# Splitting the tile list by token chunk in a fused attention and mixture-of-experts kernel

**Profiler page.** The page is one execution under the profiler, slowest core; times in us unless marked ns, Lnnn a source line. Parts: engine busy times, 40 slices in busy tenths (PEclk is TensorE's granted clock), DMA queues, the critical chain, the costliest instruction groups (busy, mean ns, idle before and its releaser), DMA issues.

```text
span 1685.8 us, 38090 instructions
## 1 busy us (share of the span) xinstructions
PE 1620.1 (96%) x13713; PEld 789.9 (47%) x13714; DVE 1437.2 (85%) x1729; ACT 1267.1 (75%) x2383; POOL 566.4 (34%) x827
## 2 busy tenths in 40 slices
PE   6999999999999999999999999999999999988994
PEld 3633444444444444444444444444444444567883
DVE  5388999999999999999999999999999992476455
ACT  3126888888888888888888888888888887405662
POOL 3121243333333333333333333333333345473221
PEclk9999999999999999999999999999999999998997
DMA  7435354423232334333423222323232014495466
GB/s 220 103 107 120 48 119 113 98 67 81 83 87 68 93 71 90 73 97 72 87 69 93 68 68 68 93 68 68 69 95 69 18 43 143 154 360 193 151 215 248
DMA packets 87862, 179.03 MB, mean 106 GB/s; under 512 B 21246, under 2 KB 25342, under 8 KB 86960
## 3 DMA queue, kind: packets, MB, share of 16 engines
q1 hardware_dynamic: 50464, 87.22, 22.1%
q0 software_dynamic: 34624, 88.25, 16.6%
q10 hardware_dynamic: 2640, 1.59, 0.4%
HBM read 91.14 MB, written 86.23 MB: 105 GB/s over the span
## 4 chain that ended last, share of the span: by engine, by line
PE 91%; DMA 3%; ACT 2%; issue 2%; DVE 2%; POOL 1%; SPq 0%; ACTq 0%; DVEq 0%; POOLq 0%
PE bank L1068 35%; PE bank L1029 25%; PE bank L1058 16%; PE bank L1237 6%; PE bank L980 5%; ACT o_acc L866 1%; PE bank L1020 1%; PE bank L1266 1%; DMA at_lo<-at_parts 1%; DMA scratch<-y_rows 1%; PE bank L1280 1%; PE bank L1039 0%; DMA xs<-slots_x 0%; PE bank L970 0%; DMA sums_rec<-sums 0%
## 5 line engine op out<-in xcount | busy, mean ns | idle before, releaser
L1378 DVE TENSOR_REDUCE max_kc<-bank 128x1 f32<-128x1024 f32 x1024 | 1243.3, 1222 | 64.5 <-PE bank L1029 48.4
L889 ACT ACTIVATE arena_p<-bank 128x512 f32<-128x512 f32 x2048 | 1109.7, 595 | 172.2 <-PE bank L1058 133.4
L1068 PE MATMUL bank<-arena_p,v_cur 128*32 128x256 f32 x8192 | 653.6, 391 | 10.6 <-ACT o_acc L866 10.6
L1029 PE MATMUL bank<-k_st,q_st 48*128 48x512 f32 x2048 | 511.8, 497 | 0.8 <-ACT qf L836 0.8
L1058 PE MATMUL bank<-q_st,k_st 50*128 50x512 f32 x2048 | 440.8, 405 | 0.8 <-ACT arena_p L889 0.8
L1029 PEld LDWEIGHTS bank<-k_st,q_st 48*128 48x128 f32 x2048 | 190.6, 183 | 427.9 <-issue 398.3
L1058 PEld LDWEIGHTS bank<-q_st,k_st 50*128 50x128 f32 x2048 | 294.9, 185 | 31.7 <-ACT arena_p L889 19.0
L1068 PEld LDWEIGHTS bank<-arena_p,v_cur 128*32 128x32 f32 x8192 | 162.9, 108 | 296.2 <-issue 154.6
L529 POOL DMA_DIRECT2D sums<-o_acc x128 | 64.8, 513 | 338.4 <-ACT o_acc L866 333.4
L532 POOL DMA_DIRECT2D sums_rec<-sums x32 | 18.2, 570 | 213.2 <-DVE sums L1408 213.2
L980 PE MATMUL bank<-xT,arena_p 128*128 128x512 f32 x160 | 83.5, 636 | 2.1 <-ACT xT L827 2.1
(11 more groups left out here) (204 smaller groups left out, 1001.1 us busy)
## 6 DMA issues: line engine op xcount, KB each, us to landing
slots_x<-pad_row POOLq DMA_DIRECT2D x27, 1295.0 KB, 5.9
q_st<-q_parts SPq DMA_DIRECT2D x192, 128.0 KB, 4.7
xs<-slots_x SPq DMA_DIRECT2D x39, 259.0 KB, 2.7
q_parts<-parts SPq DMA_DIRECT2D x16, 512.0 KB, 3.2
we_raw<-in_L_ffn_expert_w POOLq DMA_DIRECT2D x8, 1024.0 KB, 6.3
at_parts<-o_hl POOLq DMA_DIRECT2D x128, 64.0 KB, 2.3
we_his<-o_hl POOLq DMA_DIRECT2D x32, 256.0 KB, 2.4
we_hi<-we_his SPq DMA_DIRECT2D x8, 1024.0 KB, 10.1
```

What stands on the lines that cost most here:

```text
L889: act.activation(probs[:, u % PRING, :], bank[:, ring_bank(("score", u)), :], ACT.Exp, scale=SCALE).then_inc(p_ready, 1)
L1029: return pe.matmul(bank[:, 2 + 2 * (m % 2) + q, :], q_st[r:r + CROW, j % SLOTS, h, qt * P:(qt + 1) * P], k_st[r:r + CROW, key_slot(j // NC ...
L1068: mm = pe.matmul(bank[32 * h:32 * h + 32, 6, half], v_cur[:, kt, :], probs[:, (REP * kt + h) % PRING, half], start=(kt == 0 and part == 0) ...
L1378: dve.reduce_max(max_kc[:, m:m + 1], bank[:, 2 + 2 * (m % 2):4 + 2 * (m % 2), :].rearrange("p a s -> p (a s)"), AX.X).then_inc(m_done, 1)
```

**Old kernel.**

| what | before |
|---|---|
| median time | 1703.83 us |
| time of the profiled execution | 1687.52 us |
| its span | 1685.8 us |
| TensorE busy | 1620.1 us (96%) |
| VectorE busy | 1437.2 us (85%) |
| ScalarE busy | 1267.1 us (75%) |
| GpSimd busy | 566.4 us (34%) |
| bytes moved by DMA | 179.03 MB, mean 106 GB/s |

**Reference program.**

```python
x = x + attention(layernorm(x))                 # [1, 2048, 512]
gate_logits = xf @ gate_w.T                     # xf = layernorm(x), [2048, 512]
top_vals, top_idx = jax.lax.top_k(gate_logits, 2)
w = jax.nn.softmax(top_vals, axis=-1)
y_all = jnp.einsum('td,eod->teo', xf, expert_w) + expert_b[None]
y_sel = jnp.take_along_axis(y_all, top_idx[:, :, None], axis=1)
out = x + jnp.sum(y_sel * w[:, :, None], axis=1)
```

**Change tried.** The other 30 tiles are listed in three groups instead of two: those that complete chunks 0 and 1, those that complete chunk 2, and those that chunk 3 completes. After `S_NEXT` = 31 slots all rows of token tiles 8 to 11 are in `y_rows` as well. The list of the 30 is computed in two halves of 15 (beside slots 1 to 4, and 8, 10 and 12), each against 3 x 8 pairs of group and expert instead of 2 x 8. The returns beside the slots begin at slot 27's load instead of slot 31's and are twelve; four follow after the last slot, into the buffers of the slots' inputs and outputs.

```diff
-    COUNTED = (EARLY_C - 1, NC - 1)
+    COUNTED = tuple(range(EARLY_C - 1, NC))
+    GROUPS = NC - EARLY_C + 1
+    S2 = S1 + (NS - S1) // 2
+    S_NEXT = 2 * (NC - 1) * TT + E - 1
...
-        fin_place = [n % FIN for n in range(N_EARLY + FIN)] + [3, 4, 5, 6] + [N_EARLY % FIN]
+        N_EARLY, N_NEXT = EARLY_C * TT, (NC - 1) * TT
+        fin_place = [n % FIN for n in range(N_NEXT)] + [3, 4, 5, 6]
...
-            FIRST_BACK = S_EARLY + 8
+            FIRST_BACK = S_EARLY + 4
             for s in range(S1, NS):
+                if s == S2:
+                    sp.wait_ge(list_ready, 3)
                 load_slots(s)
                 n = s - FIRST_BACK
-                if n == 0:
+                if n in (0, N_EARLY):
                     for b in range(SR):
-                        sp.wait_ge(y_dma[b], landed(b, S_EARLY))
-                if 0 <= n < N_EARLY:
+                        sp.wait_ge(y_dma[b], landed(b, S_EARLY if n == 0 else S_NEXT))
+                if n >= 0:
                     bring_back(n)
-                if 0 <= n - 3:
+                if n >= 3:
                     store_tile(n - 3)
...
-            for n in range(N_EARLY, NKT - 1):
+            for n in range(N_NEXT, NKT):
                 bring_back(n)
-            store_tile(N_EARLY)
-            bring_back(NKT - 1)
-            for n in range(N_EARLY + 1, NKT):
+            for n in range(N_NEXT, NKT):
                 store_tile(n)
...
+            def next_tiles():
+                tiles_for(pair_of[:, 1, 2, :], have[:, :])
+
-            def other_tiles(part):
+            def other_tiles(part, lo=S1, hi=NS):
...
-                    link(dve.tensor_scalar(upto_pair[:, 1, :], upto_pair[:, 1, :], upto_pair[:, 0, E - 1:E], None, ALU.add))
+                    for a in range(1, GROUPS):
+                        link(dve.tensor_scalar(upto_pair[:, a, :], upto_pair[:, a, :], upto_pair[:, a - 1, E - 1:E], None, ALU.add))
...
+                    for a in range(1, GROUPS - 1):
+                        link(dve.scalar_tensor_tensor(expert_f[:, 0, mine], pair_done[:, :, (a + 1) * E - 1], -float(E),
+                                                      expert_f[:, 0, mine], ALU.mult, ALU.add))
...
                 if n == 7:
                     place_rows(2)
+                    next_tiles()
...
-            FIRST_ADD = S_EARLY + 6
+            PLACE_AT, PARTS_AT, PARTS2_AT = 0, (1, 2, 3, 4), (8, 10, 12)
+            ADD_AT = [S_EARLY + 2 + n for n in range(N_EARLY)] + [S_NEXT + 4 + n for n in range(TT)]
             for s in range(NS):
                 slot_step(s)
...
+                if s in PARTS_AT:
+                    other_tiles(PARTS_AT.index(s), S1, S2)
+                if s in PARTS2_AT:
+                    other_tiles(1 + PARTS2_AT.index(s), S2, NS)
...
-                if 0 <= s - FIRST_ADD < N_EARLY:
-                    add_rows(s - FIRST_ADD)
-            for n in range(N_EARLY, NKT):
+                if s in ADD_AT:
+                    add_rows(ADD_AT.index(s))
+            for n in range(N_NEXT, NKT):
                 add_rows(n)
```

More of the change, by code:

```diff
@@ L83, in preln_attention_moe @@
     S1 = 2 * EARLY_C * TT - E + 1
-    COUNTED = (EARLY_C - 1, NC - 1)
+    COUNTED = tuple(range(EARLY_C - 1, NC))
+    GROUPS = NC - EARLY_C + 1
+    S2 = S1 + (NS - S1) // 2
     TRING = 8
     S_EARLY = 2 * EARLY_C * TT + E - 1
+    S_NEXT = 2 * (NC - 1) * TT + E - 1
+    assert (NS - S1) % 2 == 0
     GV = KVD + E
@@ L145, in preln_attention_moe @@
         slot_no = sb("slot_no", [P, NS - S1, 1])
-        pair_no = sb("pair_no", [P, 1, 2 * E])
+        pair_no = sb("pair_no", [P, 1, GROUPS * E])
         tok_no = sb("tok_no", [P, NKT])
@@ L174, in preln_attention_moe @@
         tiles_of = sb("tiles_of", [P, 4, E])
-        pair_of = sb("pair_of", [P, 3, 2, E])
+        pair_of = sb("pair_of", [P, 3, GROUPS, E])
         expert_f = sb("expert_f", [P, 3, NS])
@@ L189, in preln_attention_moe @@
         scratch, be_hl = scratch_sb[:, :], be_hl_sb[:, :]
-        pair_grid = scratch[:, 128:128 + 2 * E * E].rearrange("p (a e j) -> p a e j", a=2, e=E)
-        pair_done = scratch[:, 0:(NS - S1) * 2 * E].rearrange("p (s e) -> p s e", e=2 * E)
+        pair_grid = scratch[:, 128:128 + GROUPS * E * E].rearrange("p (a e j) -> p a e j", a=GROUPS, e=E)
+        pair_done = scratch[:, 0:(S2 - S1) * GROUPS * E].rearrange("p (s e) -> p s e", e=GROUPS * E)
         be_raw = rec_b[:, :]
@@ L250, in preln_attention_moe @@
         FIN = 3
-        N_EARLY = EARLY_C * TT
-        fin_place = [n % FIN for n in range(N_EARLY + FIN)] + [3, 4, 5, 6] + [N_EARLY % FIN]
+        N_EARLY, N_NEXT = EARLY_C * TT, (NC - 1) * TT
+        fin_place = [n % FIN for n in range(N_NEXT)] + [3, 4, 5, 6]
         assert len(fin_place) == NKT
@@ L459, in _ @@
                       allow_small_or_imprecise_dtypes=True).then_inc(pool_step, 1)
-            pool.iota(pair_no[:, :, :], [[0, 1], [1, 2 * E]], base=0, channel_multiplier=0,
+            pool.iota(pair_no[:, :, :], [[0, 1], [1, GROUPS * E]], base=0, channel_multiplier=0,
                       allow_small_or_imprecise_dtypes=True).then_inc(pool_step, 1)
@@ L777, in _ @@
             sp.wait_ge(list_ready, 2)
-            FIRST_BACK = S_EARLY + 8
+            FIRST_BACK = S_EARLY + 4
             for s in range(S1, NS):
+                if s == S2:
+                    sp.wait_ge(list_ready, 3)
                 load_slots(s)
                 n = s - FIRST_BACK
-                if n == 0:
+                if n in (0, N_EARLY):
                     for b in range(SR):
-                        sp.wait_ge(y_dma[b], landed(b, S_EARLY))
-                if 0 <= n < N_EARLY:
+                        sp.wait_ge(y_dma[b], landed(b, S_EARLY if n == 0 else S_NEXT))
+                if n >= 0:
                     bring_back(n)
-                if 0 <= n - 3:
+                if n >= 3:
                     store_tile(n - 3)
[L789 to L792, removed]
+            assert NS - FIRST_BACK == N_NEXT
+            for n in range(N_NEXT - 3, N_NEXT):
                 store_tile(n)
@@ L1487, in full_tiles_taken @@
                 tiles_for(pair_of[:, 1, 1, :], have[:, :])
-            def other_tiles(part):
-                mine, left = slice(S1, NS), [P, NS - S1, 2 * E]
+            def next_tiles():
+                tiles_for(pair_of[:, 1, 2, :], have[:, :])
+            def other_tiles(part, lo=S1, hi=NS):
+                mine, left = slice(lo, hi), [P, hi - lo, GROUPS * E]
                 of, first, upto_pair = pair_of[:, 0], pair_of[:, 1], pair_of[:, 2]
+                number_ = slot_no[:, lo - S1:hi - S1, :]
                 flat = lambda pairs: pairs.rearrange("p a e -> p (a e)").unsqueeze(1).to_broadcast(left)
@@ L1496, in other_tiles @@
                     tiles_for(tiles_of[:, 1, :], have[:, :])
[L1497 to L1500, removed]
+                    link(dve.tensor_tensor(of[:, 0:GROUPS - 1, :], first[:, 1:GROUPS, :], first[:, 0:GROUPS - 1, :], ALU.subtract))
+                    link(dve.tensor_tensor(of[:, GROUPS - 1, :], tiles_of[:, 1, :], first[:, GROUPS - 1, :], ALU.subtract))
+                    link(dve.tensor_tensor(pair_grid[:, :, :, :], of.unsqueeze(2).to_broadcast([P, GROUPS, E, E]),
+                                           upto[:, :, :].unsqueeze(1).to_broadcast([P, GROUPS, E, E]), ALU.mult))
                     link(dve.reduce_sum(upto_pair, pair_grid[:, :, :, :], AX.X))
-                    link(dve.tensor_scalar(upto_pair[:, 1, :], upto_pair[:, 1, :], upto_pair[:, 0, E - 1:E], None, ALU.add))
+                    for a in range(1, GROUPS):
+                        link(dve.tensor_scalar(upto_pair[:, a, :], upto_pair[:, a, :], upto_pair[:, a - 1, E - 1:E], None, ALU.add))
                 elif part == 1:
-                    link(dve.tensor_tensor(pair_done[:, :, :], flat(upto_pair), slot_no[:, :, :].to_broadcast(left), ALU.is_le))
+                    link(dve.tensor_tensor(pair_done[:, :, :], flat(upto_pair), number_.to_broadcast(left), ALU.is_le))
                     link(dve.reduce_sum(expert_f[:, 2, mine], pair_done[:, :, :], AX.X))
@@ L1512, in other_tiles @@
                                                   expert_f[:, 1, mine], ALU.mult, ALU.subtract))
-                    link(dve.tensor_tensor(expert_f[:, 1, mine], expert_f[:, 1, mine], slot_no[:, :, 0], ALU.add))
+                    link(dve.tensor_tensor(expert_f[:, 1, mine], expert_f[:, 1, mine], number_[:, :, 0], ALU.add))
                 else:
@@ L1519, in other_tiles @@
                     link(dve.tensor_tensor(expert_f[:, 1, mine], expert_f[:, 1, mine], expert_f[:, 2, mine], ALU.add))
-                    list_out(S1, NS - S1)
+                    list_out(lo, hi - lo)
             def turned_wo(j):
@@ L1683, in _ @@
             row_gates(0)
-            FIRST_ADD = S_EARLY + 6
+            PLACE_AT, PARTS_AT, PARTS2_AT = 0, (1, 2, 3, 4), (8, 10, 12)
```

(18 more changed lines are left out.)

**Predicted.** The prediction took TensorE to bound the kernel beside the slots and the returns to bound it after the last slot. 1703.8 us less 6.3 at the end plus 0.5 for traffic gave about 1698 us, range 1695 to 1702.

**Outcome.** New time over old: 0.997, so close to no change.

The changed kernel takes 1699.9 us (median of 6 runs, 1694.3 to 1703.0) and the kernel before, on the same chip, 1703.5 us (6 runs, 1701.4 to 1705.0): ratio 0.997, 95% interval 0.9956 to 0.9983. The medians differ by 3.6 us; the ratio stands for about 5.1 us less (2.9 to 7.5). A second timing gave 1703.1 us (12 runs) against 1705.9 us (35 runs): 2.9 us between the medians, ratio 0.998, interval 0.9965 to 0.9994, which is about 3.4 us less (1.0 to 6.0). Further down, differences of measured times go by the ratio.

A forecast was written before the change was run, and what follows sets the result against it.

The forecast's parts named there:

- The end: After the last slot: four of eight returned tiles leave, their transfer goes, fixed parts stay; 6.3 us taken off.
- the traffic: Beside the slots: the stretch with full DMA engines grows from about eight slots to twelve; 0.5 us allowed.
- TensorE should not notice: After load 27: SyncE waits about 3.6 us for slot 22's y, but loads run four slots ahead.
- The second half of the list hides beside VectorE's work: List's second half, beside the slots: VectorE is busy only 13.1 of 30 us there, so it hides.
- The first half of the list: VectorE's path, slots 1 to 4: narrower operations (360 elements for 480) but three more small ones; taken as even.
- The strongest way to the other side: Twelve slots of full DMA queues starve TensorE about 1 us a slot, ending near 1709 us; slower by over 0.2%: 0.06.

**Why the prediction was right, and which of its steps failed.**

The forecast was 1698 us in a range of 1695 to 1702 us, from 1703.8 us less 6.3 us at the end and plus 0.5 us for the traffic: 5.8 us gained. Measured were 1699.9 us, 3.6 us between the medians and 5.1 us by the ratio, and 3.4 us by the ratio of a second timing. The way and the main cause were right; what the change costs was put too low.

**The cause.** The kernel is faster because four of the eight token tiles that were brought back after the last slot are now brought back beside the slots. With only that taken from the kernel before (four tiles left out of the end, nothing added), the time fell by 7.2 us (4.6 to 9.6). In the traces the stretch from the start of the last slot to the end of the span is 26.6 to 27.1 us in the three captures with eight tiles at the end and 19.7 to 20.2 us in the five with four. The new list with the returns as before gained nothing: 1.7 us slower, interval from 0.3 us faster to 3.8 us slower.

**The end: right.** The forecast took 6.3 us off, between the 8.5 us that the transfers of four tiles take at 372 GB/s and the 6 us read from the addition of the fourth tile; no working gave the 6.3 itself. It is 6.4 to 7.0 us in the traces and 7.2 us by the clock.

**"TensorE should not notice" SyncE's wait: failed, at the second wait.** The forecast followed the first wait only (the y of slot 22, the rows that slot writes back, behind the load of slot 27, about 3.6 us), counted four slots of lead for each load, and gave 0.5 us to all the traffic. But ScalarE's program takes a load ahead of the input of the slot before, so load 36 was wanted during slot 34, at 1665.1 us, some two slots earlier than TensorE multiplies it. The first wait did no harm, though SyncE stood 4.8 us in it and two returns went ahead of load 28: the DMA engines were busy to 0.34 from 1627 to 1632 us. The second, for the y of slot 30 behind load 35, falls into full DMA engines: that y took 4.83 us to land and not 2.1 us, SyncE stood 5.6 us, and two returns and a store went out ahead of load 36. TensorE came late to slot 35 by 0.9 us in one capture and 1.2 us in the other (4.35 and 4.67 us for a step of 3.43 us). With the wait and its returns moved behind load 36 the step was 3.43 us again, and 3.44 us with the wait in its place but tiles 8 to 11 not brought back. Neither the wait nor the full engines alone did it.

The Trainium skill, page "DMA: Bandwidth & Descriptors", section "Two DMAs through the same engine are not ordered", asks that the issuing engine wait on the first DMA's semaphore before it issues a dependent one. This kernel's returns obey it, and the trace shows the price where that engine also feeds the slots: 5.6 us without a load. The same page, section "Issuing engines are not separate DMA queues", says that DMAs started by different engines run on the same 16 DMA engines and interleave, so that starting them from several saves only the sequencer's time. The trace agrees in that GpSimd's scatter of y landed in 4.83 us beside SyncE's returns and in 2.11 us at the end, ahead of the last returns.

**"The second half of the list hides beside VectorE's work": nearly.** Mean busy time hid a peak. VectorE had half of each slot free, but the part put at slot 12 is a run of 3.3 us in one step of 3.44 us, and slot 14 is 0.4 us late in every capture of a kernel with the new list.

**The first half of the list, taken as even: held.** Slots 0 to 13 take 51.9 to 52.9 us with the new list against 53.1 and 53.3 us without (aside from the 49.4 us of the first capture of before, which lacks a halt ahead of the slots that all others have).

**What the forecast left out.** It put nothing on the stretch ahead of the slots. Of what the change adds there only the count of chunk 2's tiles is seen by itself: 1.2 us more between the residual additions of token tiles 7 and 8. A halt behind them, of 11 to 12 us at token tile 12, took it up (23.0 to 23.1 us from tile 7 to tile 12 in four captures with the count and in two without). But the whole stretch from tile 7's addition to slot 14 is longer: 99.2 and 100.5 us in two captures of the changed kernel, against 97.9 us in the capture of the kernel before that has the halt and 97.7 us in that with four tiles left out. Slot 14's 0.4 us are in these figures. The rest lies behind tile 12, most of it just ahead of slot 0 (7.7 and 8.2 us from tile 15's addition against 6.5 us), where ScalarE waits about 2 us for the first rows. Why they come later is open: the kernel with the new list and the returns as before took 6.5 us there.

**The sum.** From VectorE's residual addition of token tile 7, just ahead of the first step that the change adds there, to the end of the span the changed kernel's two captures take 202.1 and 204.1 us and the kernel before's, in the capture with the halt, 206.8 us: 4.7 and 2.7 us less. That is 6.8 and 6.4 us gained at the end, 0.8 and 1.1 us lost from slot 14 to slot 38 (nearly all of it at slot 35), and 1.3 and 2.6 us lost from tile 7 to slot 14. The two timings gave 5.1 us (2.9 to 7.5) and 3.4 us (1.0 to 6.0). The forecast had 0.5 us for all that is lost. So the loss ahead of slot 14 is as large as the one that was followed to its cause, or larger, and of it only slot 14's 0.4 us has a cause. It rests on two captures against one. Ahead of tile 7, where the change does nothing that these traces show, the eight captures lie up to 11 us apart (that addition starts between 1492 and 1503 us), so whole spans do not show it. The timing of the kernel with the wait one load later (ratio 0.9956) was taken in another comparison than the second one of the changed kernel (0.998); that difference (about 4 us) is larger than the 1 us that slot 35 explains and is not claimed for it.

**The strongest way to the other side** was TensorE starved by 1 us a slot over twelve slots of full DMA queues. It did not come: one slot of twelve was late. The granted clock did not change beside the slots: 1.00 from 1580 to 1670 us, and 1.00 from 1580 to 1660 us in the kernel before.

**What to carry to other kernels.**

Work moved from the end to a place beside the main loop is worth what it took at the end; a part of its bill comes from the queue that issues it. Where one engine issues both the loop's loads and the moved transfers in order, follow every wait put between two loads: how long its data take to land when the DMA engines are full, and how many transfers then go out ahead of the next load. Placed one load later, the wait was 2.9 us long and not 5.6 us, and made no slot late. And hide a computation by the longest run in one step, not by the mean busy share of the stage.

**What the runs showed of the hardware.**

- While SyncE stood in its wait, the DMA engines drained and then did almost nothing. DMA activity of the kernel after from 1652 to 1664 us, in 40 slices of 0.3 us:

```profile
DMA  9999999999999999999776522110397387899799
GB/s 391 417 389 376 389 389 403 397 425 385 419 398 411 396 396 424 397 391 411 296 275 260 213 103 96 41 41 0 137 396 300 27 89 205 341 376 348 246 389 335
```

  About 400 GB/s until 1657.7 us, then down to nothing at 1660 us, just ahead of the returns that could have filled it. The mean from 1640 to 1670 us (336 GB/s) hides this.
- A halt of 9 to 12 us at token tile 12 (once at tile 11), in which TensorE, ScalarE and VectorE all stand, came in seven captures of eight. The one without it lies 14 us below the kernel's own timed runs; from tile 7's addition to slot 14 it is 13.0 us shorter than the same kernel's other capture (84.9 against 97.9 us), 10.0 us of it at the halt and the rest behind it. What ends the halt was not identified: the profile names "issue" and "remote". It took up the 1.2 us of work put ahead of it (23.0 to 23.1 us from tile 7 to tile 12 with that work and without).
